# Eight groups through four one-bank PSUM buffers for the turned adjacency rows

## The edit

A row is cut into eight groups of three or four blocks instead of six of four or five. They go through four PSUM buffers of one bank (512 f32) instead of two of two banks. Transposes are issued three groups ahead of the product instead of two, and `adjT` has four buffers instead of three. The side tasks of the loop get new group numbers, near the same blocks of the row. Three small tables of the second stage move into `wrow`, and its hidden layer names the four banks as four buffers.

```diff
-GROUPS = [(0, 5), (5, 5), (10, 4), (14, 4), (18, 4), (22, 4)]
+GROUPS = [(0, 4), (4, 3), (7, 3), (10, 3), (13, 3), (16, 3), (19, 3), (22, 4)]
-GW = 5 * P
-NBUF = 3
-AHEAD = 2
+GW = 4 * P
+NTP = 4
+NBUF = 4
+AHEAD = 3
-FIRST = AHEAD * GW
+FIRST = GROUPS[AHEAD][0] * P
-        tp = [pb(f"tp{i}", [P, 1024]) for i in range(2)]
+        tp = [pb(f"tp{i}", [P, GW]) for i in range(NTP)]
...
# ScalarE (act): after the eviction of group g
-                            if g == 3 and not (isinstance(i, int) and i == 0):
+                            if g == 4 and not (isinstance(i, int) and i == 0):
                                 root(i - 1, 1 - s)
-                            if g == 5 and not (isinstance(i, int) and i == 0):
+                            if g == 7 and not (isinstance(i, int) and i == 0):
                                 gate_in(i - 1)
-                            if weights and g in (1, 4):
-                                split(r - 1, 2 * s + (g == 4))
+                            if weights and g in (1, 5):
+                                split(r - 1, 2 * s + (g == 5))
...
# VectorE (dve): after the eviction of group g; choose and mark stay at g == 0
-                            if g == 1 and not first:
+                            if g == 2 and not first:
                                 residual(i - 1, 1 - s, r if s else r - 1)
-                            if g == 2 and not first:
+                            if g == 3 and not first:
                                 statistics(i - 1, 1 - s)
...
-                            if g == 3 and not first:
+                            if g == 4 and not first:
                                 normalise(i - 1, 1 - s, r if s else r - 1)
-                            if g == 4 and not second:
+                            if g == 6 and not second:
                                 positions(i - 2, s)
...
# TensorE (pe): turn_adj
-                    need(pe, adj_lo, n - 1)
+                    need(pe, adj_lo, n - NTP + 1)
...
# TensorE (pe): body, ahead of product(i, s, g)
                             if not first:
-                                if g == 4:
+                                if g == 6:
                                     turn_norm(i - 1, 1 - s)
-                                if g == 5:
+                                if g == 7:
                                     gate(i - 1)
-                            if g == 3 and not (isinstance(i, int) and i < 2):
+                            if g == 4 and not (isinstance(i, int) and i < 2):
                                 rank(i - 2, s)
                             product(i, s, g)
```

More of the change, by code:

```diff
@@ L192, in gnn_moe @@
             [("pair", 3), ("pair", 4), ("stats", 14)],
[L193 to L196, removed]
+            [("stats", 18), ("root", 2), ("pair", 5)],
+            [("pair", 6), ("pair", 7), ("stats", 20)],
+            [("pair", 8), ("stats", 24)],
+            [("stats", NT), ("root", 3), ("pair", 9), ("pair", 10)],
+            [("pair", 11)],
+            [("pair", 12), ("pair", 13)]]
         def pairs(eng, body):
@@ L249, in gnn_moe @@
         e_raw, start_t, base_f = (pool_w[:, 1536 + 64 * i:1536 + 64 * i + TILES] for i in range(3))
-        h_ps = [tp[a // 2][:, 512 * (a % 2):512 * (a % 2) + 512].rearrange("p (c n) -> p c n", c=2)
-                for a in range(KB)]
+        h_ps = [tp[a][:, :].rearrange("p (c n) -> p c n", c=2) for a in range(KB)]
         xT_ps = small[:, :].rearrange("p (k n) -> p k n", k=KD)
@@ L259, in gnn_moe @@
         cum = sb("cum", [P, E], f32)
-        e_f = sb("e_f", [P, TILES], f32)
-        e_i = sb("e_i", [P, TILES], i32)
-        base_i = sb("base_i", [P, TILES], i32)
+        e_f = wrow[:, 0:TILES]
+        e_i = wrow[:, 64:64 + TILES].bitcast(i32)
+        base_i = wrow[:, 128:128 + TILES].bitcast(i32)
         used_i = pool_w[:, 1920:1921].bitcast(i32)
@@ L415, in body @@
                             need(act, mm_done, n - NBUF + 1)
-                            nc.scalar.activation(adjT[:, g % NBUF, 0, 0:nb * P], tp[g % 2][:, 0:nb * P],
+                            nc.scalar.activation(adjT[:, g % NBUF, 0, 0:nb * P], tp[g % NTP][:, 0:nb * P],
                                                  ACT.Copy, scale=S_ADJ).then_inc(adj_hi, 1)
-                            if g == 3 and not (isinstance(i, int) and i == 0):
+                            if g == 4 and not (isinstance(i, int) and i == 0):
                                 root(i - 1, 1 - s)
-                            if g == 5 and not (isinstance(i, int) and i == 0):
+                            if g == 7 and not (isinstance(i, int) and i == 0):
                                 gate_in(i - 1)
-                            if weights and g in (1, 4):
-                                split(r - 1, 2 * s + (g == 4))
+                            if weights and g in (1, 5):
+                                split(r - 1, 2 * s + (g == 5))
                 def root(i, s):
@@ L652, in body @@
                             dve.wait_ge(adj_hi, n + 1)
-                            nc.vector.scalar_tensor_tensor(adjT[:, g % NBUF, 1, 0:nb * P], tp[g % 2][:, 0:nb * P],
+                            nc.vector.scalar_tensor_tensor(adjT[:, g % NBUF, 1, 0:nb * P], tp[g % NTP][:, 0:nb * P],
                                                            S_ADJ, adjT[:, g % NBUF, 0, 0:nb * P], ALU.mult,
@@ L663, in body @@
                                 mark(i - 2, s)
-                            if isinstance(i, int) and i == 1 and g == 3:
+                            if isinstance(i, int) and i == 1 and g == 4:
                                 dve.wait_ge(const_set, 3)
                                 dve.wait_ge(const_ld, 48)
-                            if g == 3 and not first:
+                            if g == 4 and not first:
                                 normalise(i - 1, 1 - s, r if s else r - 1)
-                            if g == 4 and not second:
+                            if g == 6 and not second:
                                 positions(i - 2, s)
@@ L776, in turn_adj @@
                         pe.wait_ge(adj_ld[s], 16 * r + 16 * two(i))
-                    need(pe, adj_lo, n - 1)
+                    need(pe, adj_lo, n - NTP + 1)
                     for b in range(nb):
-                        last = nc.tensor.transpose(tp[g % 2][:, b * P:(b + 1) * P],
+                        last = nc.tensor.transpose(tp[g % NTP][:, b * P:(b + 1) * P],
                                                    adj_in[:, s, (b0 + b) * P:(b0 + b + 1) * P], ident[:, :])
```

## The computation

```python
x = x + adj @ (layernorm(x) * W)
n = layernorm(x)
scores, idx = top_k(n @ Wg + bg, 2)
h = relu(n @ W1 + b1)               # for each expert
y = h @ W2 + b2
x = x + sum(take(y, idx) * softmax(scores))
```

## The kernel as it stood

| what | value |
|---|---|
| median time | 734.65 us |
| the profiled execution, its span | 734.2 us |
| mean granted TensorE clock | 0.965 |
| TensorE busy | 653.7 us (89%) |
| VectorE busy | 503.4 us (69%) |
| ScalarE busy | 322.8 us (44%) |
| GpSimd busy | 287.4 us (39%) |

### Its profile

The page is one execution under the profiler, slowest core; times in us unless marked ns, Lnnn a source line. Parts: engine busy times, 40 slices in busy tenths (PEclk is TensorE's granted clock), DMA queues, the critical chain, the costliest instruction groups (busy, mean ns, idle before and its releaser), DMA issues. The chain is left out here.

```text
span 734.2 us, 18114 instructions
## 1 busy us (share of the span) xinstructions
PE 653.7 (89%) x4788; PEld 470.8 (64%) x4789; DVE 503.4 (69%) x1517; ACT 322.8 (44%) x599; POOL 287.4 (39%) x363
## 2 busy tenths in 40 slices
PE   1599899999898999999916999999999999999991
PEld 1267566666565667777716777777777777776760
DVE  4957677676676777667662777776777667776771
ACT  3646566665564653333302443343334333443331
POOL 3564354444354441111120244344344434343443
PEclk9889999999999999999967999999999999999997
DMA  8457678677576674646143233332233323332332
GB/s 288 159 179 275 235 243 273 208 271 255 198 260 246 205 279 148 217 156 206 47 156 78 38 69 54 64 72 51 57 72 72 62 46 72 72 68 44 71 43 29
DMA packets 53386, 103.49 MB, mean 141 GB/s; under 512 B 5421, under 2 KB 45675, under 8 KB 50155
## 3 DMA queue, kind: packets, MB, share of 16 engines
q1 hardware_dynamic: 40058, 84.71, 35.3%
q0 software_dynamic: 12064, 17.18, 12.3%
q10 hardware_dynamic: 1232, 1.20, 0.5%
HBM read 80.36 MB, written 22.71 MB: 140 GB/s over the span
## 5 line engine op out<-in xcount | busy, mean ns | idle before, releaser
L794 PE MATMUL acc<-hid,adjT 128*128 128x512 f16 x676 | 233.6, 386 | 9.2 <-POOL hid L483 9.2
L796 PE MATMUL acc<-hid,adjT 128*128 128x256 f16 x676 | 186.8, 276 | 0.0
L1117 PE MATMUL tp<-adj_in,w1s 128*128 128x256 f16 (+1 forms) x1488 | 160.2, 265 | 2.7 <-issue 2.1
L1132 PE MATMUL acc<-w2s,hid 128*128 x456 | 149.9, 379 | 2.2 <-issue 1.2
L1117 PEld LDWEIGHTS tp<-adj_in,w1s 128*128 x1488 | 137.4, 98 | 21.9 <-issue 4.8
L416 ACT ACTIVATE adjT<-tp 128x640 f16<-128x640 f32 (+1 forms) x156 | 97.7, 627 | 89.3 <-PE tp L779 82.0
L653 DVE SCALAR_TENSOR_TENSOR adjT<-tp,adjT 128x640 f16<-128x640 f32 (+1 forms) x156 | 112.9, 729 | 33.3 <-ACT adjT L416 32.3
L779 PE MATMUL tp<-ident,adj_in 128*128 128x128 f32 x676 | 105.4, 284 | 31.5 <-DVE adjT L653 20.0
L980 POOL DMA_INDIRECT out_dram<-adj_in,zi x62 | 96.8, 1560 | 91.4 <-ACT adj_in L932 78.2
L1134 PE MATMUL acc<-w2s,hid 128*128 x456 | 124.3, 273 | 0.0
L779 PEld LDWEIGHTS tp<-ident,adj_in 128*128 128x128 f32 x676 | 79.8, 145 | 59.3 <-DVE adjT L653 29.1
(11 more groups left out here) (132 smaller groups left out, 628.8 us busy)
## 6 DMA issues: line engine op xcount, KB each, us to landing
adj_in<-in_adj_dram SPq DMA_DIRECT2D x24, 1663.5 KB, 9.4
wst<-in_L_ffn_W_dram SPq DMA_DIRECT2D x32, 512.0 KB
adj_in<-x_rows SPq DMA_DIRECT2D x31, 260.0 KB, 3.3
hid<-in_L_ffn_b_dram SPq DMA_DIRECT2D x31, 128.0 KB
out_dram<-xin SPq DMA_DIRECT2D x26, 128.0 KB, 3.5
xin<-in_x_dram SPq DMA_DIRECT2D x25, 128.0 KB
x_rows<-padrow POOLq DMA_DIRECT2D x7, 260.0 KB, 3.9
adj_in<-in_adj_dram SPq DMA_DIRECT2D x1, 1455.6 KB, 8.0
```

The source lines that it names most:

```text
L794: nc.tensor.matmul(acc[s][:, :, :], adjT[:, g % NBUF, 0, b * P:(b + 1) * P], hid[:, blk, :, :], start=(blk == 0), stop=False, skip_group_c ...
L796: last = nc.tensor.matmul(acc[s][:, 1, :], adjT[:, g % NBUF, 1, b * P:(b + 1) * P], hid[:, blk, 0, :], start=False, stop=(blk == NT - 1), ...
L1117: last = nc.tensor.matmul(h_ps[c // 2][:, c % 2, slots], w, xT[:, s, xv, k, slots], start=(k == 0 and n == 0), stop=(k == KD - 1 and n == 2))
L1132: nc.tensor.matmul(acc[h][:, :, :], hsp[:, s, 0, c, at], w, start=(c == 0), stop=False, skip_group_check=True)
```

## On the chip

Run time went up by 1.4%.

The changed kernel takes 746.57 us (median of 4 runs, 746.09 to 748.07) against 735.65 us before (4 runs on the same chip, 733.42 to 737.64): 1.0137 times, 95% interval 1.0101 to 1.0173. It is about 11 us slower.

What follows compares the result with a forecast made beforehand. The prediction took TensorE to set the time in the adjacency stage, though not full while weights are split. From 734.65 us it took 8 us of won transpose waits, with added evictions off the path: 726.6 us, range 718 to 738.

Steps and rivals of the forecast that it cites:

- The transposes' wait of 15.3 us for VectorE can be won: Adjacency stage, 60 to 340 us: TensorE's transposes wait 15.3 us, 18 times, for VectorE's second eviction of a buffer; winnable.
- About 0.85 us of extra slack against a mean stall of 0.85 us, so half, 8 us, comes back: Adjacency stage: four buffers and three groups ahead give transposes some 0.85 us more slack; about 8 us won.
- The sum: Whole kernel: 734.65 - 8 = 726.6 us, with the second stage keeping its work.
- Two more evictions per row cost VectorE 0.32 us, off the path: Each row: two more evictions' fixed parts cost VectorE 0.32 us, off the path, as VectorE is busy 31.37 of 45 us.
- It ends slower, at about 742 us (the sum gives 742.7), if VectorE's chain through choosing, marking and the residual ends each product's wait: Adjacency rows: VectorE's chain, cut by shorter groups, adds 0.32 us in each of 25 rows; chance of slower 0.16.
- VectorE's late spells ahead of the normalisation stay: Ahead of the normalisation: VectorE's 17.2 us of waiting for a scatter stays despite the change.

## Afterwards

### Why the prediction was wrong

The main cause of the loss: the change moved GpSimd's weight work into the routing work of VectorE. In 16 of the 26 rows ScalarE and GpSimd split experts' weights into f16 parts, two splits a row; GpSimd's share of one, the low part, is a single instruction of 2.13 us on 1024 columns. The first split of a row stands on ScalarE behind the eviction of group 1. It kept that number in the change, but the end of group 1 moved from block 10 of the row to block 7. In the two rows compared ScalarE reached the split about 0.7 us earlier against VectorE's choose and mark, and the low part, which follows it, began 2.07 instead of 2.75 us behind the start of choose. Choose and mark need 2.3 to 2.6 us, so in 9 of 16 rows a VectorE instruction of 0.16 to 0.29 us stood for up to 2.1 us until GpSimd was done, the next evictions came late, and the products waited: 21.9 us in all. With only that split moved one eviction later, to block 10 again, the changed kernel took 738.45 instead of 746.57 us: 8.1 of the 10.9 us lost came back. With that split moved one eviction earlier in the kernel before, that one was slower by 7 us (743.16 us), with the groups and buffers it always had.

Point by point:

- *The transposes' wait of 15.3 us for VectorE can be won.* The mechanism was right: with four buffers the transposes never wait for VectorE. But those 15.3 us were not caused by too few buffers alone. With GpSimd's low part cut into four instructions and nothing else touched, the kernel before has 7.0 us of that wait and takes 726.25 us, about 10 us less: a good part of what the prediction meant to hide behind a longer look-ahead came from the same collisions, at the positions and the normalisation.
- *About 0.85 us of extra slack against a mean stall of 0.85 us, so half, 8 us, comes back.* This is the step that failed. It took the stalls as given and kept the length of VectorE's side tasks. The change made the stalls itself: its waits are about 1.5 us each (21.9 us in 15), longer than the slack it added. The sum had no term for GpSimd, which now came to the same memory at another time. Nor did the 8 us show up where the collision with mark was gone: with the split moved back the changed kernel still took 2.8 us more than the one before, and its waits were 17.1 us (11.1 for VectorE, 6.0 for rows of adj) against 15.3. The wait for rows of adj was another term that the prediction put at nothing: 2.3 to 9.4 us in the four traces with three groups ahead, none to 1.7 us in the four with two.
- *Two more evictions per row cost VectorE 0.32 us, off the path.* Right in kind: over 26 rows the evictions' busy time rose by 4.8 us, 0.18 us a row; summed record by record it is 7.6 us, 0.29 a row, since evictions that run back to back overlap in the trace. Where no weights are split the rows take 11.9 us after and about 12.0 before, so the finer groups neither win nor lose there.
- *It ends slower, at about 742 us (the sum gives 742.7), if VectorE's chain through choosing, marking and the residual ends each product's wait.* The place was right and the mechanism wrong: the chain did end the wait, but because marking stood still, not because of the evictions' fixed cost.
- *VectorE's late spells ahead of the normalisation stay.* They did: 13.9 us from 150 to 300 us against 17.6 before.

The trace before held a warning, from 60 to 350 us: the two small instructions of the positions, of the same form as mark's, had a mean of 380 ns against 160.

```profile
L741 DVE SCALAR_TENSOR_TENSOR junk<-hot,place 128x8 f32<-128x8 f32 x44 | 15.1, 380 | 0.8
...
L728 DVE SCALAR_TENSOR_TENSOR junk<-hot,below 128x8 f32<-128x8 f32 x44 | 5.4, 160 | 0.0
```

Their median is 165 ns and their longest 1800: some of them were standing beside a low part.

The Trainium skill, "SBUF — State Buffer", sections "Who interferes with whom" and "Summary: rules for kernel authors", says that a VectorE instruction with two SBUF inputs contends with a GpSimd instruction that reads SBUF, and that the second to issue fully blocks until the first is done. The traces agree: an instruction on eight columns with both inputs in SBUF stood for 2.09 us beside a GpSimd instruction of 2.13 us, while the residual, with one input in PSUM, took its usual 0.41 us beside another. The Trainium skill has `tensor_scalar` too among the forms that can contend (same page, "Who interferes with whom"). The trace of the kernel before agrees there too: the normalisation took 1.78 us instead of 0.41 behind a low part that had begun first.

```profile
226.17 2.12 POOL L526 TENSOR_TENSOR w1s<-wst,w1s 128x1024 f32 x1 [4.12 <-ACT w1s L444]
...
226.66 1.78 DVE L696 TENSOR_SCALAR row<-xin,mv,rstd 128x256 f32<-128x256 f32 x1 [3.53 <-DMA x_rows<-row,pos]
```

What stays open: the remaining 2 to 3 us of the changed kernel, and the 6.6 us by which it stays behind when both have cut low parts (732.87 against 726.25 us, the latter from four executions between 723.72 and 731.21). In that pair TensorE's waits differ by 14.9 - 8.7 = 6.2 us, but the two executions that were profiled lie 12.0 us apart, so the waits are half of it; the granted clock of the changed one was lower as well, 0.963 against 0.969 in the mean. Letting the rows of adj come earlier only moved the wait to VectorE (732.79 us). From the last residual to the last product of the second stage, five traces with the changed tables and banks take 351.8 to 354.2 us and three without 350.4 to 351.2; that wasn't tried by itself. Nor was it settled how much of the shift each part of the change brought. With the split behind block 10 again no row was caught, with groups, buffers and look-ahead as changed; the third group ahead alone did not bring it, since with two groups ahead 4 rows were still caught instead of 9, and the time stayed at 744.28 us.

### What to carry to other kernels

When a change cuts a loop's groups anew, look at the block of the row at which each side task then stands, not only at its group number. When it moves tasks of several engines against each other, list what runs at the same time on VectorE and GpSimd before and after, and keep small VectorE instructions with two SBUF operands, and `tensor_scalar` in SBUF, away from long GpSimd instructions; here a margin of about 0.4 us was lost, and 8 us with it. Compare an instruction's longest time with its median: a fixed-size instruction that takes ten times its median is standing for something, though the profile counts it as busy. Cutting the long GpSimd instruction into four was worth more here (about 10 us) than the look-ahead that was meant to hide the stalls.

### What the runs showed of the hardware that was not expected

- Blocked time is counted as busy: VectorE's busy time rose by 18.7 us with only 4.8 us of evictions as added work; an eight-column instruction that usually takes 0.16 us has a record of 2.12 us where it stood.
- Four GpSimd instructions of 0.67 us back to back took about 2.56 us from the first start to the last end instead of 2.13, and do not always let VectorE in between: once a small instruction stood for 2.57 us, through all four.
- In five traces with uncut low parts, 119 evictions and 90 residuals (one input in PSUM, one in SBUF) and 8 `bn_stats` (one SBUF input) began while a low part ran with at least 0.9 us to go; none was longer than usual (at most 0.83, 0.43 and 0.42 us). Of the 14 normalisations (`tensor_scalar`) that did, the shortest took 1.11 us instead of 0.41.
- The starts in the trace don't tell who came first: in the kernel before a normalisation stood for 2.34 us with its record beginning at 184.43 us, 0.07 us ahead of the low part's.
